# Gate and up of a feed-forward computed from seven block products in place of eight

## What was changed

Gate and up of a block `f` together are a product of a 2 x 2 block matrix of weights (w1 and w3, each cut in two halves of D) with a 2 x 2 block matrix of tokens (halves of D by halves of the tokens). It is computed by the Winograd form of Strassen's scheme, with seven block products in place of eight. GpSimd makes the weight sums S1 to S4 in place in `w13_in` and all seven low parts; ScalarE makes the seven high parts in two copies (three plain blocks, four sums). The token sums T1 to T4 are made once for each expert by VectorE. A block product is 6 matmuls into one bank of a ring of six, shared by products, turned tiles and down tiles in program order; ScalarE copies the first product, and VectorE adds the others up. Silu goes to one of two further banks, where VectorE multiplies it by up. The hidden values go through a ring of four blocks, split at once; the down products run in four groups (`AFTER`: after block 3 for blocks 0 to 2, and so on), and VectorE adds each group into `acc`, which is loaded with x2 and stored at the expert's end. The rings of the weight parts are two deep for w13 and three for w2. The loop over the experts is unrolled.

```diff
 def feed_forward(nc, sem, x2, w1, w3, w2, out, B, S):
...
+    H = C // 2
+    XT = 4
+    RING, W2RING = 4, 3
+    NF = E * FC
+    PG1X11, PG2X21, PU2T4, PS1T1, PS3T3, PS4X22, PS2T2 = range(7)
+    ORDER = (PG1X11, PG2X21, PS4X22, PS2T2, PS3T3, PU2T4, PS1T1)
+    BANKS = 6
+    AFTER = {3: (0, 1, 2), 6: (3, 4, 5), 8: (6, 7), 10: (8, 9, 10)}
+    LATE = (3, 6)
+    TURNS = {2: (0, 1), 3: (2, 3), 6: (4, 5), 7: (6, 7)}
...
+        w13_in = sb("w13_in", [P, 2, 4, H, P])
+        w13_hi = sb("w13_hi", [P, 2, 7, H, P], F32R)
+        w13_lo = sb("w13_lo", [P, 2, 7, H, P], F32R)
...
+        up = sb("up", [P, 2, T])
+        hid_hi = sb("hid_hi", [P, RING, 2, T], F32R)
+        hid_lo = sb("hid_lo", [P, RING, 2, T], F32R)
+        acc = sb("acc", [P, NT, D])
+        ring_ps = [psum(f"ring_ps{n}", [P, T]) for n in range(BANKS)]
+        hid_ps = [psum(f"hid_ps{n}", [P, T]) for n in range(2)]
...
+            def weights_low(k):
+                if not exists(k):
+                    return
+                w, hi, lo = w13_in[:, k % 2], w13_hi[:, k % 2], w13_lo[:, k % 2]
+                pool.wait_ge(w_high, k + 1)
+                g_.tensor_tensor(lo[:, 0:3], w[:, 1:4], hi[:, 0:3].bitcast(F32), ALU.subtract).then_inc(w_low, 1)
+                pool.wait_ge(w_low, k + 1)
+                g_.tensor_tensor(w[:, 1], w[:, 1], w[:, 0], ALU.subtract).then_inc(s3_made, 1)
+                g_.tensor_tensor(w[:, 0], w[:, 0], w[:, 3], ALU.add).then_inc(s1_made, 1)
+                pool.wait_ge(s3_made, k + 1)
+                pool.wait_ge(s1_made, k + 1)
+                g_.tensor_tensor(w[:, 3], w[:, 3], w[:, 1], ALU.subtract).then_inc(s2_made, 1)
+                pool.wait_ge(s2_made, k + 1)
+                g_.tensor_tensor(w[:, 2], w[:, 2], w[:, 3], ALU.subtract).then_inc(s4_made, 1)
+                pool.wait_ge(s_high, k + 1)
+                g_.tensor_tensor(lo[:, 3:7], w[:], hi[:, 3:7].bitcast(F32), ALU.subtract).then_inc(s_low, 1)
+            def low_w2(k):
+                pool.wait_ge(w2_high, k + 1)
+                g_.tensor_tensor(w2_lo[:, k % W2RING], w2_in[:, k % 2], w2_hi[:, k % W2RING].bitcast(F32),
+                                 ALU.subtract).then_inc(w2_low, 1)
+            def tokens_low(e, j):
+                pool.wait_ge(x_high, 7 * e + ORDER.index(j) + 1)
+                g_.tensor_tensor(x_lo[:, j], xf[:, j], x_hi[:, j].bitcast(F32), ALU.subtract).then_inc(x_low_pool, 1)
+            weights_low(0)
+            for j in LOW_POOL:
+                tokens_low(0, j)
+            for e in range(E):
                 for f in range(FC):
+                    k = e * FC + f
+                    for late in LATE:
+                        if f == late + 1:
+                            low_w2(k - 1)
+                    weights_low(k + 1)
+                    if f not in LATE:
+                        low_w2(k)
+                    if f == FC - 1 and e + 1 < E:
+                        for j in LOW_POOL:
+                            tokens_low(e + 1, j)
...
+            def free_bank(unit):
+                n = PLACE[unit] - BANKS
+                if n < 0:
+                    return
+                kind, a, b = UNITS[n]
+                if kind == "turn":
+                    pe.wait_ge(xf_made, a * NT + b + 1)
+                elif kind == "down":
+                    pe.wait_ge(down_added, (NG * a[0] + a[1]) * NT + b + 1)
+                elif b == PS1T1:
+                    pe.wait_ge(up2_made, a + 1)
+                    pe.wait_ge(gate2_made, a + 1)
+                else:
+                    pe.wait_ge({PG1X11: first_copied, PG2X21: gate1_made, PS4X22: gate2_begun, PS2T2: base_made,
+                                PS3T3: both_made, PU2T4: up1_made}[b], a + 1)
...
+            def multiply(k, j):
+                e, f = divmod(k, FC)
+                if f == 0:
+                    if j in LOW_DVE:
+                        pe.wait_ge(x_low_dve, len(LOW_DVE) * e + LOW_DVE.index(j) + 1)
+                    else:
+                        pe.wait_ge(x_low_pool, len(LOW_POOL) * e + LOW_POOL.index(j) + 1)
+                pe.wait_ge(w_low if j in (PG1X11, PG2X21, PU2T4) else s_low, k + 1)
+                free_bank(("product", k, j))
+                for c in range(H):
+                    hi, lo = w13_hi[:, k % 2, j, c], w13_lo[:, k % 2, j, c]
+                    pe.matmul(bank(k, j)[:], hi, x_hi[:, j, c], start=(c == 0), stop=False)
+                    pe.matmul(bank(k, j)[:], hi, x_lo[:, j, c], start=False, stop=False)
+                    mm = pe.matmul(bank(k, j)[:], lo, x_hi[:, j, c], start=False, stop=(c == H - 1))
+                mm.then_inc(product, 1)
+            def down(e, g, tiles, part):
+                group = GROUPS[g]
+                for n in tiles:
+                    if part[0] == group[0]:
+                        free_bank(("down", (e, g), n))
+                    half, cols = n // (NT // 2), slice(n % (NT // 2) * P, (n % (NT // 2) + 1) * P)
+                    for f in part:
+                        k = e * FC + f
+                        pe.wait_ge((hid_low1, hid_low2)[half], k + 1)
+                        pe.wait_ge(w2_low, k + 1)
+                        hi, lo = hid_hi[:, k % RING, half, cols], hid_lo[:, k % RING, half, cols]
+                        pe.matmul(down_bank(e, g, n)[:], hi, w2_hi[:, k % W2RING, :], start=(f == group[0]), stop=False)
+                        pe.matmul(down_bank(e, g, n)[:], hi, w2_lo[:, k % W2RING, :], start=False, stop=False)
+                        mm = pe.matmul(down_bank(e, g, n)[:], lo, w2_hi[:, k % W2RING, :], start=False,
+                                       stop=(f == group[-1]))
+                    if part[-1] == group[-1]:
+                        mm.then_inc(down_summed, 1)
...
+                    k = e * FC + f
+                    for j in ORDER:
+                        multiply(k, j)
+                        if e + 1 < E and j == PS3T3:
+                            for n in TURNS.get(f, ()):
+                                turn(e + 1, n)
+                    if f in AFTER:
+                        g = GROUPS.index(AFTER[f])
+                        if f in AFTER[f]:
+                            down(e, g, range(4), AFTER[f][:-1])
+                            down(e, g, range(4), AFTER[f][-1:])
+                            down(e, g, range(4, NT), AFTER[f])
+                        else:
+                            down(e, g, range(NT), AFTER[f])
...
+            def weights_high(k):
+                if not exists(k):
+                    return
+                act.wait_ge(w13_loaded[k % 2], 64 * (k // 2 + 1))
+                if k >= 2:
+                    act.wait_ge(product, summed(k - 2, PU2T4))
+                f_(w13_hi[:, k % 2, 0:3], w13_in[:, k % 2, 1:4], ACT.Copy).then_inc(w_high, 1)
+            def high_s(k):
+                if not exists(k):
+                    return
+                act.wait_ge(s4_made, k + 1)
+                if k >= 2:
+                    act.wait_ge(product, summed(k - 2, PS1T1))
+                f_(w13_hi[:, k % 2, 3:7], w13_in[:, k % 2], ACT.Copy).then_inc(s_high, 1)
...
+            def copy_turned(e, n):
+                act.wait_ge(turned, e * NT + n + 1)
+                if n == 0 and e > 0:
+                    act.wait_ge(x_low_dve, len(LOW_DVE) * e)
+                    act.wait_ge(x_low_pool, len(LOW_POOL) * e)
+                half, cols = n // (NT // 2), slice(n % (NT // 2) * P, (n % (NT // 2) + 1) * P)
+                to = PS3T3 if half else PG1X11
+                f_(xf[:, to:to + 2].rearrange("p j c t -> p (j c) t")[:, :, cols],
+                   turn_bank(e, n)[:].rearrange("p (c t) -> p c t", c=C), ACT.Copy).then_inc(xf_made, 1)
+            def tokens_high(e, j):
+                if j in (PG1X11, PG2X21, PS4X22):
+                    act.wait_ge(xf_made, (e + 1) * NT)
+                else:
+                    act.wait_ge({PS2T2: t2_made, PS3T3: t3_made, PS1T1: t1_made, PU2T4: t4_made}[j], e + 1)
+                if e > 0:
+                    act.wait_ge(product, summed(e * FC - 1, j))
+                f_(x_hi[:, j], xf[:, j], ACT.Copy).then_inc(x_high, 1)
+            def copy_first(k):
+                act.wait_ge(product, summed(k, PG1X11))
+                if k > 0:
+                    act.wait_ge(gate1_made, k)
+                    act.wait_ge(base_made, k)
+                f_(first[:], bank(k, PG1X11)[:], ACT.Copy).then_inc(first_copied, 1)
+            def silu(k, half):
+                act.wait_ge((gate1_made, gate2_made)[half], k + 1)
+                if k > 0:
+                    act.wait_ge((hid_low1, hid_low2)[half], k)
+                f_(hid_ps[half][:], gated[:, half], ACT.Silu).then_inc((silu1_made, silu2_made)[half], 1)
+            def hidden_high(k, half):
+                act.wait_ge((hid1_made, hid2_made)[half], k + 1)
+                if k >= RING:
+                    act.wait_ge(down_summed, down_done(k - RING))
```

(279 more changed lines are left out.)

318 lines of the change are left out of this document (100 added, 218 removed).

## The computation

```python
x = x + _L0_attn_ref(_layernorm(x), ...)        # time mixing
h = _layernorm(x)
x = x + _L0_ffn_ref(h, w1, w3, w2)

def _L0_ffn_ref(inputs, w1, w3, w2):
    x = inputs.reshape(B, E, C, D)              # E = 8 experts, C = 256 tokens of a batch
    gate = jnp.einsum('becd,edf->becf', x, w1)
    up = jnp.einsum('becd,edf->becf', x, w3)
    h = jax.nn.silu(gate) * up
    return jnp.einsum('becf,efd->becd', h, w2).reshape(B, T, D)
```

## The kernel as it stood

| | before |
|---|---|
| median of three runs | 2550.3 us (2547.63 to 2551.38) |
| the profiled execution, time | 2554.26 us |
| its span | 2552.5 us |
| mean granted TensorE clock | 0.970 |
| TensorE busy (matmuls) | 2323.2 us, 91% |
| VectorE busy | 1232.7 us, 48% |
| ScalarE busy | 1208.8 us, 47% |
| GpSimd busy | 783.9 us, 31% |

### Its profile

One profiled execution on the slowest core, in us unless ns is written; L12 is line 12 of the kernel. 1 busy time (PEld: TensorE's weight loads), 2 busy tenths in 40 slices (PEclk: granted clock), 3 DMA queues, 4 the chain that ended last, 5 costly groups with the idle time before them and its releaser, 6 DMA issues.

```text
span 2552.5 us, 28473 instructions
## 1 busy us (share of the span) xinstructions
PE 2323.2 (91%) x9936; PEld 1848.2 (72%) x9936; DVE 1232.7 (48%) x1567; ACT 1208.8 (47%) x1955; POOL 783.9 (31%) x599
## 2 busy tenths in 40 slices
PE   4777888888888867799999999999999999999999
PEld 3655667666666655588888888888888888888887
DVE  6889998888899971314114115115115115115112
ACT  5888888888888862223223223223223223223221
POOL 4333444444545523231131131131221230230220
PEclk9887999999999989899999999999999999999999
DMA  3000111111111113322223223222222222223211
GB/s 99 21 29 17 46 50 50 50 52 60 60 61 58 42 42 107 120 83 87 66 83 95 68 74 94 71 88 86 63 91 83 76 77 91 75 70 95 63 53 58
DMA packets 166326, 175.97 MB, mean 69 GB/s; under 512 B 13616, under 2 KB 103728, under 8 KB 166192
## 3 DMA queue, kind: packets, MB, share of 16 engines
q1 hardware_dynamic: 166192, 174.12, 22.0%
HBM read 140.52 MB, written 33.55 MB: 68 GB/s over the span
## 4 chain that ended last, share of the span: by engine, by line
PE 59%; DVE 0%; ACT 0%; DMA 0%; issue 0%; SPq 0%; ACTq 0%
PE gate_ps L1179 6%; PE up_ps L1181 6%; PE gate_ps L1181 6%; PE up_ps L1180 6%; PE gate_ps L1180 6%; PE up_ps L1179 6%; PE down_ps L1208 6%; PE down_ps L1210 6%; PE down_ps L1209 6%; PE turn_ps L1172 1%; DMA xt<-x 0%; DVE xt L1325 0%; DVE xT_lo L1332 0%; DVE bn L1315 0%; DVE mv L1319 0%
## 5 line engine op out<-in xcount | busy, mean ns | idle before, releaser
L1142 POOL TENSOR_TENSOR w_lo<-w_in,w_hi 128x512 fp32r<-128x512 f32 x176 | 223.9, 1295 | 1103.1 <-ACT w_hi L1238 1103.1
L1342 DVE TENSOR_TENSOR hid<-up_ps,gated 128x512 f32<-128x512 f32 x176 | 121.8, 692 | 824.6 <-PE up_ps L1181 823.7
L1260 ACT ACTIVATE gated<-gate_ps 128x512 f32<-128x512 f32 x176 | 105.2, 598 | 667.3 <-PE gate_ps L1181 667.3
L321 PE MATMUL acc_ps<-mix_hi,w_hi 128*128 128x512 f32 x768 | 322.2, 420 | 87.4 <-DVE G L767 43.0
L250 POOL TENSOR_TENSOR mix_lo<-mixed,mix_hi 128x512 fp32r<-128x512 f32 x192 | 275.4, 1443 | 396.0 <-ACT mix_hi L452 396.0
L322 PE MATMUL acc_ps<-mix_lo,w_hi 128*128 128x512 f32 x768 | 314.3, 409 | 0.0
L323 PE MATMUL acc_ps<-mix_hi,w_lo 128*128 128x512 f32 x768 | 314.2, 409 | 0.0
L1179 PE MATMUL gate_ps<-xT_hi,w_hi 128*128 128x512 f32 x704 | 279.2, 397 | 3.0 <-DVE xT_lo L1332 2.8
L1208 PE MATMUL down_ps<-w_hi,hid_hi 128*128 128x512 f32 x704 | 279.8, 397 | 0.0
L1180 PE MATMUL gate_ps<-xT_lo,w_hi 128*128 128x512 f32 x704 | 278.6, 396 | 0.0
L1181 PE MATMUL gate_ps<-xT_hi,w_lo 128*128 128x512 f32 x704 | 278.5, 396 | 0.0
(11 more groups left out here) (119 smaller groups left out, 4099.8 us busy)
## 6 DMA issues: line engine op xcount, KB each, us to landing
w_in<-w SPq DMA_DIRECT2D x264, 256.0 KB, 3.4
xres<-x SPq DMA_DIRECT2D x128, 256.0 KB, 2.9
xin<-x SPq DMA_DIRECT2D x64, 256.0 KB, 2.8
x<-xout SPq DMA_DIRECT2D x64, 256.0 KB, 2.0
xt<-x SPq DMA_DIRECT2D x32, 512.0 KB, 4.0
out<-xout SPq DMA_DIRECT2D x64, 256.0 KB, 3.2
rw<-wT_k SPq DMA_DIRECT2D x1, 1024.0 KB, 5.5
rw<-wT_v SPq DMA_DIRECT2D x1, 1024.0 KB, 7.7
```

What stands on the lines that cost most here:

```text
L321: pe.matmul(acc_ps[:, g, :], hi, mix_hi[:, c, :], start=(c == 0), stop=False)
L1142: g_.tensor_tensor(w13_lo[:, f % R, n], w13_in[:, f % 2, n], w13_hi[:, f % R, n].bitcast(F32), ALU.subtract).then_inc(w13_low, 1)
```

## Timing with the edit

About level: a run takes 0.29% less time than it did.

The changed kernel takes 2544.81 us beside 2552.34 us for the kernel before (medians of 20 executions each): a ratio of 0.9971, with a 95% interval of 0.9963 to 0.9978. That is 7.5 us faster, where 52 had been forecast. One execution of the changed kernel took 4423 us, in a slow state whose cause is not known, and the ratio is of the others. The profiled execution took 2544.36 us, its span is 2542.4 us, the mean granted TensorE clock 0.959 (before 0.970), TensorE is busy for 2233.5 us (before 2323.2), VectorE for 1872.8, ScalarE for 1388.6 and GpSimd for 1279.3 us.

A forecast was written before the change was run, and what follows sets the result against it. The prediction took TensorE alone to bound the kernel from 1060 us to the end. It summed 2550 - 123 (fewer matmuls) + 56 (waits) + 15 (later start) = 2498 us, range 2440 to 2555.

The forecast's parts named there:

- the loop of ScalarE and GpSimd: Weights high, low, sums, sums high, sums low, two buffers deep: closes in 10.5 to 12 us; some blocks have only 9.8.
- 528 matmuls fewer, at 0.233 us: Block products: 6 of 48 matmuls go from each of 88 blocks, taking 123 us off TensorE's path.
- waits of TensorE beside other engines: Waits on the ScalarE and GpSimd loop in blocks 2, 3 and 6: 7 us an expert, 56 us.
- later start of the products: First expert starts some 15 us later, since all tokens must be turned, summed and split first.
- VectorE's work: Eleven operations of 0.69 us, 7.6 us a block, and 22 us of accumulation an expert; said to fit on average.
- The strongest way to the other side: GpSimd and VectorE slow each other; loop 12.5 us at seven blocks an expert, 151 us waits, near 2593 us; slower 0.13.
- GpSimd's 8.4 us a block: GpSimd's work per block: 2304 elements of w13 and 512 of w2 at 2.53 ns, some 8.4 us.
- A block's share of TensorE: Average time of a block, 14.2 us, into which the other engines' work was said to fit.

## Afterwards

### Why the prediction was right in its saving and wrong in its size

**The main cause of the outcome.** The seven products save 123 us of TensorE, and 115 of these are given back: TensorE waits, and runs at the lower clock behind the long waits. 78 of the 115 us hang on one GpSimd step, the low parts of the four weight sums (2.4 us in each of 88 blocks). With that step cut to 1/16 of its columns the kernel took 2467 us in place of 2545. With the step's length put back as memsets, which read nothing, it took 2505 us. So 38 us come with its length in the loop of ScalarE and GpSimd, and 40 us with its reads of SBUF (the parts put back in this order; another order may share them out a little differently). TensorE's waits in the three kernels are 66 us as changed, 45 with the memsets and 17 with the step cut; the rest of the differences is for the most part matmuls at the lower clock. The other 37 of the 115 us stay when the step is cut: the products start some 9 us later than before the change, and those 17 us of waits are mostly turned tiles that wait for VectorE's layer norm.

**What the reads do.** VectorE's token sums T2 to T4 take two operands from SBUF. In the changed kernel they took 2.7, 3.3 and 2.2 us; with the memsets in place of the step, or with the step cut, 1.2 to 1.3. Sums cut to 8 elements still took 1.6 and 1.2 us when GpSimd was at work, and 0.16 us when it was not, so this is a wait and no slower pace. The Trainium skill, page "SBUF — State Buffer", section "Who interferes with whom", states it: a VectorE instruction with two SBUF inputs and a GpSimd instruction that reads SBUF shut each other out for a whole instruction, and one that only writes does not. The trace agrees in both points. It works the other way too: three times an expert GpSimd's low part of w2 took 2.2 to 2.3 us in place of 1.3, beside T3, beside T2 and T4, and beside VectorE's low parts of tokens; the last of these stands right before the last down group. T2 and T4 stand in block 9 in the middle of the chain from up and gate to the next high weights, so the last down group waited 4.6 us in each of seven experts. With nearly all of the token sums left out that wait was 2.6 us.

The steps of the forecast, one by one, in spans of the profiled executions (2552.5 before, 2542.4 after):

| step | forecast | measured |
|---|---|---|
| 528 matmuls fewer, at 0.233 us | -123 | -123 |
| waits of TensorE beside other engines | +56 | +66 |
| matmuls at the lower clock after them | none | +26 |
| later start of the products | +15 | +11 |
| what the waits cost beyond their listed length | none | +9 |

The last line is 7 us because the profile counts a wait from the modelled end of the matmul before, some 0.16 us after the next one would have started, and 2 us because the first matmul behind a wait of 4.6 us takes 0.56 us to the next start.

**The step that failed** is the 56 us of waits. It held only the products' waits in the loop of ScalarE and GpSimd, which came to 27 us, and put two terms at nothing: the down group of the last block (32 us) and the matmuls at the lower clock (26 us).

- *That TensorE sets the pace and the saving is 528 x 0.233 us* was right: between the waits the matmuls start 0.23 us apart as before.
- *That the loop of ScalarE and GpSimd would be too long for blocks without a down group behind them, at 7 us an expert* named the right engine and was too big in this place: the products wait 27 us in all for the low sums, 3.4 us an expert, mostly in blocks 2, 5 and 6, where 2, 3 and 6 had been named.
- *That the down group of the last block costs nothing* was never said but stood in the sum, and it is the largest term of the waits: 32 us. VectorE's work was added up as an average (it fits, 70% busy); its token sums were not placed in their chain, and that GpSimd's reads lengthen them was not in the sum. With nearly all of the token sums left out the kernel took 2515 us, 30 us less.
- *That a wait costs no more than its own length* failed too: after the waits of 4.6 us and most of those of 1.8 us a run of 6 to 13 matmuls starts 0.43 us apart, 26 us more than before in all. With GpSimd's step cut these runs are gone with the waits. The Trainium skill, page "TensorE: Matmul & The Clock Gate", section "Part 1: The HAM clock gate (the "warmup" mystery)", names the two levels, 1.2 GHz after idling and 2.4 GHz when busy; the spacing of 0.43 us at a granted clock of 0.50, behind a wait, and of 0.23 us at 1.00 agrees.
- *The late start* was near: from the 31st product matmul on each starts 11.3 us later, in an execution whose time mixing ended 2.3 us earlier, so 13.6 us after that.
- *The strongest way to the other side*, that GpSimd's operations and VectorE's chain slow each other until the loop takes 12.5 us in all seven blocks without a down group, came in its premise and not in its place: GpSimd's reads lengthened VectorE's token sums, but the products waited mostly in three blocks of an expert.
- *Two numbers of the working* are wrong and did not move the forecast. GpSimd's 8.4 us a block belong to 2816 elements of w13 (768 + 4 x 256 + 1024) beside the 512 of w2, and not to 2304; its steps measured some 8.6 us. A block's share of TensorE is 66 x 0.233 = 15.4 us, and not 14.2.

The waits with all that they cost, the clock included, came to 101 us where 56 had been forecast; the start cost 4 us less than forecast. That accounts for the difference between the forecast 52 us and the 10 us by which the span got shorter.

A first explanation fell too. With the low part of w2 put ahead in GpSimd's and ScalarE's queues of the last block the kernel took 2530 us, 15 us less and not the 46 expected: the group then waited 2.8 us for the low part of the hidden values, whose high part ScalarE makes behind the same late weights, and the clock fell as before. What the 40 us of the reads are made of, hold by hold, was not measured.

### What to carry to other kernels

When a change moves work from a full TensorE to engines with room, look for the chain that crosses several of them between two uses of TensorE and put its length against the time until the next use, block by block; a mean busy share of 57% hid all of this. Price a wait on TensorE with the slow matmuls behind it (here 26 us on 66). And check whether VectorE's operations on two SBUF operands fall together with GpSimd's work: an operation of 1.2 us can become one of 3.3 us and stand in the middle of somebody else's chain.

### What the runs showed of the hardware that was not expected

- A VectorE operation on two SBUF operands of 8 elements took 1.6 us beside a GpSimd operation that read SBUF, and 0.16 us without one; beside GpSimd's memsets one of 1024 elements kept its 1.2 us.
- In the changed kernel six of seven waits of TensorE of only 1.8 us were followed by 8 or 9 matmuls 0.43 us apart; the waits of 0.7 and 0.9 us were followed by none.
